# Stage boundaries of a six-stage kernel: clearing and raising semaphores inside the next stage's program

### What is the reference?

```python
mod0, mod1 = (silu(c) @ wmod for each block)            # shifts, scales, gates
h = layernorm(x) * (1 + ca) + sa
x = x + ga * gated_attention(h)                          # relu^2 attention, width 512
h = layernorm(x) * (1 + cb) + sb
x = x + gb * experts(h)                                  # 64 experts, top 8, and 2 shared ones
h = layernorm(x) * (1 + ca) + sa
x = x + ga * attention_with_composed_values(h)           # 16 heads, 8 value rows, projections
h = layernorm(x) * (1 + cb) + sb
x = x + gb * time_mixing_ffn(h)
```

### Which lines change?

The two extra blocks are gone. The clears are issued by GpSimd inside the next stage's block, after its first small instructions; the counters are raised by TensorE as the first thing in its program of the next stage. Both run while the other engines are already in the stage. A stage may not use a number that still waits to be cleared, which an assertion guards.

```diff
 class Room:
-    raised = []
+    raised, retired = [], []
...
     def sem(self, name):
         semaphore = self.ctx.enter_context(self.nc.semaphore(f"{self.name}_{name}"))
+        assert semaphore.num not in Room.retired
         Room.raised.append(semaphore)
         return semaphore
...
-def start_counters(nc, room):
-    with nc.Block() as block:
-        @block.gpsimd
-        def _(pool):
-            for counter in room.counters:
-                pool.sem_inc(counter, START)
-
-
-def clear_semaphores(nc):
-
-    numbers = sorted({semaphore.num for semaphore in Room.raised})
-    Room.raised.clear()
-    with nc.Block() as block:
-        @block.gpsimd
-        def _(pool):
-            start = 0
-            for n in range(1, len(numbers) + 1):
-                if n == len(numbers) or numbers[n] != numbers[n - 1] + 1:
-                    pool.sem_clear(range(numbers[start], numbers[n - 1] + 1))
-                    start = n
+def start_counters(engine, room):
+    for counter in room.counters:
+        engine.sem_inc(counter, START)
+
+
+def retire_semaphores():
+
+    Room.retired += sorted({semaphore.num for semaphore in Room.raised})
+    Room.raised.clear()
+
+
+def clear_retired(pool):
+
+    numbers, start = sorted(Room.retired), 0
+    Room.retired.clear()
+    for n in range(1, len(numbers) + 1):
+        if n == len(numbers) or numbers[n] != numbers[n - 1] + 1:
+            pool.sem_clear(range(numbers[start], numbers[n - 1] + 1))
+            start = n
...
-        start_counters(nc, room)
         with nc.Block() as block:
...
             @block.gpsimd
             def _(pool):
                 pool.memset(power[:], -0.5).then_inc(constants, 1)
+                clear_retired(pool)
                 pool.wait_ge(constants, 1)
...
             @block.tensor
             def _(pe):
+                start_counters(pe, room)
+
                 def project(batch, c, trip):
```

More of the change, by code:

```diff
@@ L1031, in _ @@
                 def _(pe):
+                    if first_block:
+                        start_counters(pe, room)
                     def turn(c, slot):
@@ L2623, in network @@
             stage_mod(nc, c_t, [wmod0, wmod1], mod, mod_cols, ga.loading(loading_ctx))
-        clear_semaphores(nc)
+        retire_semaphores()
         stage_gated_attention(nc, x, x_ga, mod, ga)
-    clear_semaphores(nc)
+    retire_semaphores()
     stage_experts(nc, x_ga, x_moe, h, h_stat, mod, mod_cols, expert_weights, dict(
```

### What did one profiled run look like?

How to read it: one execution, slowest core, us unless ns; L and a number is a source line. 1 busy time by engine, 2 the same in 40 slices (tenths; PEclk the granted TensorE clock), 3 DMA queues, 4 the chain that set the end, 5 groups by cost and what they waited for, 6 DMA issues and landing times. The chain is left out here.

```text
span 3454.9 us, 55074 instructions
## 1 busy us (share of the span) xinstructions
PE 3093.5 (90%) x18240; PEld 2538.9 (73%) x18240; DVE 2292.2 (66%) x4937; ACT 1317.6 (38%) x1835; POOL 862.0 (25%) x851
## 2 busy tenths in 40 slices
PE   3998876999999999978699999999999999976666
PEld 2777754787787778757388888888888888866665
DVE  4776637687768767757566666666666666636776
ACT  1444424332233233235344444444444444424444
POOL 0111110000000000011134444444444444453343
PEclk7999987999999999987799999999999999987888
DMA  3000015233223322334300000000000000010111
GB/s 117 19 31 25 25 34 169 78 95 106 87 79 107 93 81 92 107 118 147 87 19 18 18 18 18 18 18 18 18 18 18 18 18 18 12 54 11 52 52 40
DMA packets 152866, 187.61 MB, mean 54 GB/s; under 512 B 33044, under 2 KB 96148, under 8 KB 152220
## 3 DMA queue, kind: packets, MB, share of 16 engines
q1 hardware_dynamic: 152012, 185.53, 17.8%
q10 hardware_dynamic: 720, 0.40, 0.0%
HBM read 148.72 MB, written 32.93 MB: 53 GB/s over the span
## 5 line engine op out<-in xcount | busy, mean ns | idle before, releaser
L1982 PEld LDWEIGHTS at_out<-at_values,at_prob 128*128 128x128 f32 x8192 | 999.0, 191 | 75.1 <-issue 2.1
L1982 PE MATMUL at_out<-at_values,at_prob 128*128 (+1 forms) x8192 | 1013.6, 275 | 0.0
L2049 DVE TENSOR_REDUCE at_half_max<-at_max 128x1 f32<-128x512 f32 x1024 | 659.3, 686 | 408.0 <-PE at_max L1947 402.0
L2024 ACT ACTIVATE at_prob<-at_score 128x1024 f32<-128x1024 f32 x512 | 524.9, 1025 | 723.9 <-PE at_score L1957 722.1
L1135 ACT ACTIVATE moe_hidden<-moe_hidden,moe_b 128x512 f32<-128x512 f32 x320 | 220.5, 691 | 652.9 <-PE moe_hidden L125 595.4
L1947 PE MATMUL at_max<-at_k_stack,at_q_stack 96*128 96x512 bf16 x1024 | 326.2, 388 | 32.0 <-DMA at_k_stack<-parts_dram 20.2
L1957 PE MATMUL at_score<-at_q_stack,at_k_stack 120*128 120x512 bf16 x1024 | 307.8, 381 | 0.4 <-ACT at_prob L2024 0.4
L1913 POOL TENSOR_TENSOR at_product<-at_mixed,at_weight 128x1024 f32<-128x1024 f32 x64 | 123.0, 1922 | 714.0 <-DVE at_weight L2105 714.0
L123 PE MATMUL moe_hidden<-moe_x_t_hi,moe_w_hi 128*128 128x512 f32 x640 | 256.8, 401 | 22.8 <-PEq L932 18.4
L123 PE MATMUL moe_y<-moe_scaled_hi,moe_w_hi 128*128 128x512 f32 x640 | 255.4, 399 | 0.0
L125 PE MATMUL moe_hidden<-moe_x_t_hi,moe_w_lo 128*128 128x512 f32 x640 | 253.9, 397 | 0.0
(11 more groups left out here) (372 smaller groups left out, 5124.0 us busy)
## 6 DMA issues: line engine op xcount, KB each, us to landing
moe_spread<-expert_weights_dram SPq DMA_DIRECT2D x512, 128.0 KB, 2.9
parts_dram<-pj_parts SPq DMA_DIRECT2D x16, 768.0 KB, 3.5
at_q_stack<-parts_dram SPq DMA_DIRECT2D x384, 32.0 KB, 1.7
at_k_stack<-parts_dram SPq DMA_DIRECT2D x384, 32.0 KB, 1.7
moe_x<-x_ga_dram SPq DMA_DIRECT2D x16, 512.0 KB, 4.7
moe_load_staging<-in_moe_w_dram SPq DMA_DIRECT2D x16, 512.0 KB, 4.9
ga_x_ln<-in_x_dram SPq DMA_DIRECT2D x4, 1024.0 KB, 5.7
ga_x_res<-in_x_dram SPq DMA_DIRECT2D x4, 1024.0 KB, 5.6
```

The source lines that it names most:

```text
L1982: mm = pe.matmul(bank[:, place:place + V_USED], prob[head.half][:, j, t * P:(t + 1) * P], values[:, b * TILES + j, 0:V_USED], start=(j == ...
L2024: act.activation(prob[scoring.half][:, t], score_ps[t % 2][:], ACT.Exp).then_inc(prob_ready, 1)
L2049: vec.tensor_reduce(half_max[:, t, half:half + 1], max_ps[half][:], X_AXIS, ALU.max).then_inc(max_read, 1)
```

### What were the times without the change?

| what | value |
|---|---|
| median of 3 runs | 3458.68 us |
| the profiled execution, its own time | 3456.74 us |
| its span in the profile | 3454.9 us |
| TensorE matmul busy | 3093.5 us (90%) |
| VectorE busy | 2292.2 us (66%) |
| ScalarE busy | 1317.6 us (38%) |
| GpSimd busy | 862.0 us (25%) |
| mean granted TensorE clock | 0.94 |
| x_ga_dram<-ga_x_res, median from issue to landing | 2.9 us |
| x_moe_dram<-moe_x, median from issue to landing | 3.1 us |

### What was predicted before the run?

Work between stages, with all five engines at a barrier, sets the end: 2.8 to 3.4 us saved at each of four boundaries, perhaps 0.3 at the fifth, 11.5 to 14 us, counted as 12, giving 3447 us (range 3440 to 3454).

### Faster or slower?

The kernel needs nearly the same time, 0.43% less.

The changed kernel takes 3442.47 us (median of 7 runs, 3435.66 to 3446.24), the kernel before 3458.12 us beside it (7 runs, 3453.22 to 3462.06). The ratio is 0.9957, with a 95% interval of 0.9944 to 0.9969: faster by 10.7 to 19.4 us. The profiled execution of the changed kernel took 3442.22 us, its span is 3440.4 us, 14.5 us less than the 3454.9 us of before.

A forecast was written before the change was run, and what follows sets the result against it.

The forecast's parts named there:

- The work at the boundaries is on the path: Between stages: all five engines stand at a barrier, so whatever is done there is on the path that sets the end.
- the largest sum it gave: Over all five boundaries: the upper end, 14 us, of the predicted saving of 11.5 to 14 us.
- The mis-sized term at the boundaries: At four boundaries: 2.8 to 3.4 us saved at each, with about 0.7 us left for the barrier that stays.
- the one barrier that remains: At each of four boundaries: the barrier that stays after the change, taken as about 0.7 us.
- the store's assumed landing: Into the projection: last store issued at 1511.79, landing near 1514.9, 0.8 us before the next stage starts.
- the clearing block, for which the prediction counted 0.3: Into the projection, the boundary with a clearing block alone: perhaps 0.3 us saved.
- The price of the added increments: At a stage's start: some thirty increments on TensorE at GpSimd's price, about 0.1 us each, take 3.4 us.
- The conclusion that they are covered: At stage starts: added increments hide behind first loads; the tail's first matmul comes 5.8 us after the stage starts.
- a few early loads would wait for a counter: At stage starts: a few early loads wait for a counter's first value, at little cost.
- The other side: Strongest ways to be wrong: dearer TensorE increments or a disturbed attention loop; chance of slower 0.03.
- Increments could be several times dearer on TensorE: At stage starts: increments cost several times more on TensorE than on GpSimd; no row seen that shows it.
- The feared 16 us: Attention loop: moved code disturbs instruction fetch, 0.25 us more for each of 64 heads, giving 16 us and 3463 us.

### Why was the prediction right, and where it was off?

**The main cause.** The kernel before stopped all engines between stages while GpSimd raised up to 35 counters one by one. The 30 increments ahead of the tail took 2.3 us there (0.078 us each), and all 119 cost 9.0 us. This is what separates two kernels with the same blocks between the stages: with the clears moved into the stages and the counters still raised by GpSimd between them the kernel took 3450.30 us, and with both moved and the four raising blocks put back empty it took 3444.44 us. Of the 13.8 us that the boundaries lost, 9.0 us were thus increments. The four empty blocks made the boundaries 1.3 us longer than in the changed kernel (0.33 us each), and moving the five clearing blocks alone had made them 2.9 us shorter than before. The last 0.6 us is not the change's: the last store ahead of the attention stage took 7.87 us from its issue to SyncE's drain before and 7.29 after. Put back into the changed kernel, the five clearing blocks cost 2.6 us. The 0.3 us between these two prices is one step in the profile of the kernel before, into the experts, where 0.38 us lie between two instructions of GpSimd in the barrier (508.83 and 509.21 us) and 0.08 us ahead of the tail; why is open, as there is one profile for each kernel.

**The work at the boundaries is on the path.** The prediction said that whatever is done between stages counts in full, though no arithmetic is done there and the chain of waits hardly names it. That held: 13.8 of 14.5 us of the difference of the profiles are at the boundaries. The Trainium skill says in "Trainium Architecture — The Big Picture", section "Inside one NeuronCore", that the engines run in parallel and synchronize only through semaphores. The trace agrees: ahead of the tail SyncE drained at 3087.3 us, and its next record, a semaphore wait, comes at 3089.8 us, after GpSimd's drain at 3089.6 us.

**The size.** The prediction counted 12 us, out of 11.5 to 14, and 3447 us. The changed kernel took 3442.47 us, inside the range of 3440 to 3454, and the medians differ by 15.65 us, more than the largest sum it gave. The boundaries gave 13.8 us of it. The other 1.9 us of the medians lie elsewhere and are not explained: the interval of the difference is 10.7 to 19.4 us, and stages with the same code differ by such amounts from kernel to kernel.

The mis-sized term at the boundaries is what stays standing. The prediction took 0.7 us for the one barrier that remains, about what a boundary with a clearing block had shown (0.8 us after the store's assumed landing), and counted 2.8 to 3.4 us saved at each of four boundaries. Into the tail 0.32 us was left, and the four saved 3.1 to 3.8 us. The 0.8 us itself was read rightly: SyncE drained at 1514.90 us, where the prediction had put the landing, and the next stage began 0.82 us later. But 0.59 us of it was the clearing block, for which the prediction counted 0.3, and only 0.23 us stayed.

**The price of the added increments.** The prediction assumed that an increment costs TensorE what it costs GpSimd, about 0.1 us, in total 3.4 us for a stage. This step missed: TensorE needs 0.15 us, 4.4 us for 30, twice GpSimd's 0.078 us. The conclusion that they are covered survived, with less room than it thought. In the tail they end at 3081.7 us and the first matmul, released by its load, starts at 3082.89 us. In the gated attention, the experts and the attention stage the last increment starts 4.7, 5.4 and 3.4 us after the stage's start, and the first matmul comes 28.3, 13.7 and 7.5 us after it, within 0.1 us of the kernel before. That a few early loads would wait for a counter, at little cost, also held: the tail's load of the gates is issued 4.7 us after the stage starts, where it was 1.6 us in the kernel before, and TensorE's first matmul of the tail came 5.7 us after the stage's start in one and 5.8 us in the other. The kernel before with the block's increments on TensorE took 3461.14 us, slower than with GpSimd (ratio 1.0016, 1.0006 to 1.0025): the move to TensorE is no gain in itself, only the cover is.

**The other side.** The prediction named two ways to be wrong. Increments could be several times dearer on TensorE: they are twice as dear, and covered. And moved code could have disturbed the attention loop, at 0.25 us for each of 64 heads. That stage lasted 1437.1 us before and 1438.7 us after, and 1436.7 to 1438.4 us in the other four kernels, with no order by the change. The feared 16 us did not appear.

### What carries over to other kernels?

Where all other engines already stand at a barrier, the serial instructions of one engine count in full, from start to start: here 30 increments of 17 ns in the records held everything for 2.3 us. So read the distance between starts, and which engines have already drained. Put such chores into the next stage, on an engine whose first work waits for a load anyway, and check that the chore is shorter than that load. Comparing two boundaries with and without a block prices that block with what happens to be in it, here 35 increments; to tell the block from its content, look at the sequencers' rows, or put an empty block back.

### What did the runs show of the hardware that was not expected?

TensorE issues a bare increment every 0.15 us and GpSimd every 0.078 us (30 in 4.4 and 2.3 us), while the records show 51 and 17 ns. An empty block with its barrier of five engines costs 0.33 us, at each of the four boundaries where one was put back. The Trainium skill, "Runtime: NRT & Kernel Launch", section "The ~15µs preamble/postamble breakdown", gives about 355 ns for the round of the five engines in the launch's own barrier; the 0.33 us here is of the same order, for a barrier of the kernel.

The stages themselves differ from kernel to kernel although their code is the same but for the moved instructions at their start, the gated attention by up to 4.5 us and the tail by up to 5. The gated attention lasted 462.0 us before, 464.0 with TensorE raising the counters between the stages, and 459.6 to 461.0 in the other four kernels. The busy times of the stretch from 220 to 260 us after that stage's start show a difference. The columns are the window and its length, busy us and count of PE, PEld, DVE, ACT and POOL, then the granted TensorE clock, the DMA share and GB/s. First the kernel before:

```profile
260.20:300.20 40.00, 29.59 (x145) 25.25 (x144) 20.80 (x43) 12.69 (x19) 7.56 (x11) 0.83 0.11 33
```

The changed kernel:

```profile
257.20:297.20 40.00, 31.73 (x156) 26.91 (x155) 22.17 (x48) 14.20 (x22) 8.44 (x11) 0.87 0.18 58
```

The kernel with only the clears moved into the stages:

```profile
259.20:299.20 40.00, 32.01 (x158) 27.16 (x157) 21.50 (x44) 14.34 (x22) 8.18 (x11) 0.87 0.15 51
```

The kernel with TensorE raising the counters between the stages:

```profile
262.80:302.80 40.00, 29.71 (x144) 25.38 (x143) 20.54 (x47) 12.97 (x20) 8.47 (x11) 0.83 0.11 36
```

Where the mean granted clock of this stretch was 0.87, 156 and 158 matmuls were done in 40 us, where it was 0.83, 145 and 144; these are also the two kernels with the longer stage, and the two kernels not shown have 0.87 too. In the traces' clock records the stretch has one spell at 1.2 GHz, of 13.7 us in the two kernels with the longer stage and of 10.2 us in the other four, and the rest is at 2.4 GHz. The Trainium skill, "TensorE: Matmul & The Clock Gate", section "What's actually happening", says that a gate sets this clock by how busy TensorE has recently been; in all six kernels the clock fell in this stretch, where TensorE was busy for 30 to 32 of the 40 us, after one in which it was busy for 38; why the spell is longer in two of them these rows do not show. Whether the start of a stage relative to something else decides it, or chance, stays open: there is one profile for each kernel. Such differences can put the total of one kernel 2 to 3 us off the sum of its boundaries, as with the clears moved alone, whose profile was 6.2 us shorter than that of the kernel before and its gaps only 3.9 us. So the price of a block was read from the gaps and not from the total.
